# Normalised rows evicted straight into the feed-forward tiles, and another order of VectorE's jobs in an attention plus feed-forward kernel

## The chip, the cores and the metric

The kernel runs on one core of a Trainium2 chip. The metric is the device time of one execution in microseconds; a kernel's time is the median of its runs. The profile is of one execution, taken by the hardware profiler.

## What is computed

Eight batches of 128 tokens with 512 features go through cross attention and a gated feed-forward layer, both with a residual:

```
x = x + attn(layernorm(x), ctx)       # per batch of 128 tokens
x = x + ffn(layernorm(x))             # 1024 tokens in all

attn(q_in, c):  q, k, v = mix(q_in Wq' + bq), mix(c Wk' + bk), mix(c Wv' + bv)
                # 16 heads x 8 dims x 4 copies m; mix adds 0.1 * amp * interference over m
                w = softmax over keys of (q . k / sqrt(8)), for each head and m
                out = (w v) Wo' + bo
ffn(y):         (silu(y Wgate') * (y Wup')) Wdown'      # 512 -> 1376 -> 512
```

Everything is float32. Each matrix operand is split into a high and a low part (H and L, type fp32r), and a product is three matmuls: H x H, H x L and L x H. So each operand that TensorE reads is made by one ScalarE instruction (a copy that rounds, the high part) and one VectorE subtraction (the low part).

## The kernel before

**Steps.** plan() (lines 91 to 153) lays all work of the attention out as jobs at numbered steps, from -2 to 76. Batch b owns the eight steps 8b to 8b + 7 (PAIRS = 8): in step g TensorE computes the scores of one pair of heads (L950), and those of the pair of five steps before a second time, transposed (L959). VectorE finds the maxima of the first (L757, tile mx), which are transposed, put into the stack Qst by a small DMA of GpSimd (job "shift", L546) and so subtracted in the second. ScalarE takes the exponentials (L589) and TensorE multiplies them with the values (L982, tile Vpad) one to some steps later.

**Queues.** Every engine walks through the same steps and, within a step, through the same list of jobs, at[g], in the order of the tuple WITHIN. Each engine does its part of a job: for "proj" (a projection of q, k or v) TensorE does the matmuls (L885, a helper that all products share) and VectorE adds the bias while it moves the result from PSUM to the tile kq (L810). A "stack" job one step later transposes kq on TensorE (L1044); ScalarE and VectorE split the result into kqH and kqL, and SyncE (SP) writes these to a scratch in HBM. "stack_load" reads it back in the layout of the stacks Kst and Qst. The jobs "norm_out" (division of the attention result by its sums, L830 and L833), "oT" (its transpose, split into oTH and oTL, L713), "half_out" and "out" (product with Wo), "resid", "stats2", "norm2" (layer norm of the result), "x2T" (its transpose L1061, split into x2H and x2L) follow for the batch before the last. The q projection of batch b + 1 or b + 3 falls into a step with "norm_out" (step number 4 modulo 8), the k projection into a step with "oT" (0 modulo 8). In WITHIN both stand ahead of "proj".

**Counts.** An engine tells the others of its finished jobs by one counter (dve_done for VectorE, act_done for ScalarE, job_ready for TensorE). A wait is for the counter to reach the job's number, which is its place in that engine's order; DONE (line 197) holds the numbers of VectorE.

**The normalised rows.** The feed-forward layer reads its input from two pairs of tiles, x2[0] for batches 0 to 3 and x2[1] for batches 4 to 7 (each [128, 4, 4, 128], high and low part). Those lie in SBUF where the projection's weights WH and WL of q and the third pair of stacks lie, so they can't be written before the last q projection (step 44) and the last scores. Job "x2T" therefore evicts into x2H and x2L; job "x2" writes both to a scratch in HBM (lines 467 to 471, counter x2_written), and load_x2 (lines 416 to 420) reads them back: batches 0 to 2 in step 45, batch 3 in step 50, and 4 to 7 after the last step.

**Feed-forward.** Blocks of 128 hidden features come in from step 49 on (load_weights, tiles fin, split into gH to dL). Five blocks of the first half are begun within steps 55 to 75; the rest of the 22 follow in a plain loop in which TensorE has the down product of one block and gate and up of another.

Of the kernel before, what the change touches and what calls it, by code (L numbers as in the profile page):

```python
# [11 lines left out]
B, S, D = 8, 128, 512  # L12
H, M, DK = 16, 4, 8
KB = D // P
# [10 lines left out]
PAIRS = H // 2  # L25
# [5 lines left out]
TOK = 512  # L31
KW, QW, VW = range(3)
# [7 lines left out]
def region_last(r):  # L40
# [7 lines left out]
                split_ctx=-5, cin=-4, half_k=-1, proj_k=0, stack_k=1, load_k=3, half_v=5, proj_v=6)  # L48
# [13 lines left out]
          "x2", "stack", "norm_out", "oT", "xT", "x2T", "hl", "ffw", "half", "proj", "half_out", "out",  # L62
          "half_gate", "half_up", "gate", "up")

GATE = ((55, 56), (61, 62), (67,), (70,), (72,))

UP = ((59, 60), (63, 64), (68,), (71,), (74,))
# [2 lines left out]

SPLITS = ((53, 55, 56), (57, 58, 59), (60, 65, 66), (66, 67, 68), (70, 71, 72), (75, 75, 75), (76, 76, 76))

X2_LOADS = (45, 45, 45, 50)


def slot(b):
# [14 lines left out]
def plan():  # L91

    at = {}

    def place(step, *job):
        at.setdefault(max(step, FIRST), []).append(job)

    W = lambda w: [("W", w, k) for k in range(KB)]
    for job in (*W(KW), ("split_ctx", 0), ("norm", 0), ("bias", KW), ("bias", QW), ("xn", 0), ("cin", 0), ("proj", KW, 0),
                ("xT", 0), ("vpad",), ("xin", 0), *W(QW)[:1], ("stack", KW, 0), ("stack_load", KW, 0), *W(QW)[1:],  # L100
                ("split_ctx", 1), ("norm", 1), ("proj", QW, 0), *W(VW)[:1], ("stack", QW, 0), ("stack_load", QW, 0)):
        place(-2, *job)
    for job in (("xn", 1), *W(VW)[1:2], ("bias", VW), *W(VW)[2:3], ("xT", 1), ("xin", 1), *W(VW)[3:], ("cin", 1),
                ("biasT",), ("proj", KW, 1), ("Wo",), ("bias_dot",)):
        place(-1, *job)
    place(1, "bias_out")
    place(2, "proj", VW, 0)
    for b in range(B):
        t = PAIRS * b
        for u in range(GROUPS):  # L110
            place(t + RESULTS["shift"][u], "shift", b, u)
    for b in range(B):
        t = PAIRS * (b - 1)
        if b:
            when = {1: SECOND, 2: THIRD}.get(b, OPERANDS)
            for name in ("norm", "xn", "xT", "xin", "split_ctx", "cin"):
                if name in when:
                    place(t + when[name], name, b)
            for w, name in ((QW, "q"), (KW, "k")):
                if "half_" + name in when:  # L120
                    place(t + when["half_" + name], "half", w, b)
                if "proj_" + name in when:
                    place(t + when["proj_" + name], "proj", w, b)
                place(t + when["stack_" + name], "stack", w, b)
                place(t + when["load_" + name], "stack_load", w, b)
            place(t + when["half_v"], "half", VW, b)
            place(t + when["proj_v"], "proj", VW, b)
        t += PAIRS
        place(t + RESULTS["norm_out_0"], "norm_out", b, 0)
        place(t + RESULTS["norm_out_1"], "norm_out", b, 1)  # L130
        for name in ("xres", "oT", "half_out", "out", "resid", "x1", "stats2", "norm2", "x2T", "x2"):
            if b < B - 1:
                place(t + RESULTS[name], name, b)
            elif name != "half_out":
                place(t + LAST[name], name, b)
    for b, g in enumerate(X2_LOADS):
        place(g, "x2_load", b)
    for j, g in enumerate(LOADS):
        place(g, "ffw_load", j)
    for j, pieces in enumerate(SPLITS):  # L140
        for k, g in enumerate(pieces):
            place(g, "ffw", j, k)
    for n in range(LEAD):
        for name, at_steps in (("gate", GATE[n]), ("up", UP[n])):
            if len(at_steps) > 1:
                place(at_steps[0], "half_" + name, n)
            place(at_steps[-1], name, n)
        place(UP[n][-1] + 1, "h", n)
        place(UP[n][-1] + 1, "hl", n)
    for g, jobs in at.items():  # L150
        if g >= 0:
            jobs.sort(key=lambda j: WITHIN.index(j[0]) if j[0] in WITHIN else len(WITHIN))
    return range(FIRST, max(at) + 1), at


def build(nc, x, ctxT, Wq, Wk, Wv, WoT, bq, bk, bv, bo, mix, WgT, WuT, WdT, out):
    steps, at = plan()
# [27 lines left out]
    def freed(n, up):  # L185
# [6 lines left out]
    every = [j for g in steps for j in at.get(g, [])]  # L192
    by_act = lambda j: j[0] in ON_ACT or j[:2] == ("proj", VW) or j[0] == "bias" and j[1] != VW
    by_dve = lambda j: j == ("bias_out",) or j in JOB and j[0] not in ("shift", "biasT", "bias_dot", "norm_out") and (
        j[:2] != ("proj", VW) and (j[0] != "bias" or j[1] == VW))
    ACTED = {j: n + 1 for n, j in enumerate(j for j in every if by_act(j))}
    DONE = {j: n + 1 for n, j in enumerate(j for j in every if by_dve(j))}

    with ExitStack() as ctx:
        sem = lambda n: ctx.enter_context(nc.semaphore(n))  # L200
# [92 lines left out]
        x2 = [None, None]  # L293
# [43 lines left out]
        def since(eng, s, n):  # L337

            if n > 0:
                eng.wait_ge(s, n)  # L340

        def ended(eng, *j):

            if j[0] == "norm_out":
                eng.wait_ge(on_ready, 3 * j[1] + 1 + 2 * j[2])
            elif j[0] in ("gate", "up"):
                eng.wait_ge((hu_ready, hf_ready)[j[0] == "up"], j[1] + 1)
            elif j[0] == "bias_dot":
                eng.wait_ge(dve_done, DONE[("bias_out",)])
            elif j in DONE:  # L350
                eng.wait_ge(dve_done, DONE[j])
            else:
                eng.wait_ge(act_done, ACTED[j])

# [12 lines left out]
        def multiplied(eng, *j):  # L367

            eng.wait_ge(job_ready, JOB[j] + 1)

        def downs(n):


            return n + 1 + 3 * ((n + 1) // FB)
# [4 lines left out]
        def _(sp):  # L379
# [35 lines left out]

            def load_x2(b):
                half, t = divmod(b, TOK // S)
                sp.wait_ge(x2_written, 32 * (b + 1))
                for p in range(2):
                    sp.dma_start(x2[half][p][:, t, :, :].bitcast(F32), x2d[p, b]).then_inc(x2_in[half], 16)  # L420

# [60 lines left out]
            load_weights(len(SPLITS))  # L482

            sp.wait_ge(b_ready, B * PAIRS)
            for b in range(TOK // S, B):
                load_x2(b)
            for j in range(len(SPLITS) + 1, FB):
                load_weights(j)
# [63 lines left out]
        def _(act):  # L552
            def high(dst, src):

                act.activation(dst, src, ACT.Copy).then_inc(act_done, 1)  # L555
# [24 lines left out]
            for g in steps:  # L580
# [16 lines left out]
                for j in at.get(g, []):  # L597
# [56 lines left out]
                        high(oTH[:, :, :], ps.rearrange("p (k t) -> p k t", k=KB))  # L654
                    if j[0] == "x2T":
                        multiplied(act, *j)

                        since(act, x2_written, 32 * b)
                        high(x2H[:, :, :], ps.rearrange("p (k t) -> p k t", k=KB))
                    if j[0] == "ffw":  # L660
                        _, m, k = j
                        if (m, k) == (0, 0):
# [12 lines left out]
            for n in range(LEAD, 2 * FB):  # L675
                if n == LEAD:

                    ended(act, "x2T", B - 1)
                half_tanh(n)
                split_h_high(n)  # L680
                if len(SPLITS) <= n + 2 < FB:
                    if n + 2 == len(SPLITS):

                        act.wait_ge(x1_written, 16 * B)
                        act.wait_ge(x2_written, 32 * B)
                    for k in range(3):
                        split_weights_high(n + 2, k)

        @block.vector
        def _(dve):  # L690
# [19 lines left out]
            def low(j, dst, src, hi):  # L710

                dve.wait_ge(act_done, ACTED[j])
                return dve.tensor_tensor(dst, src, hi.bitcast(F32), ALU.subtract)  # L713
# [38 lines left out]
            for g in steps:  # L752
                if 0 <= g < B * PAIRS:
# [5 lines left out]
                    if i % 2:  # L759
# [3 lines left out]
                        if q:  # L763
# [2 lines left out]
                        dve.wait_ge(nm_ready, 2 * q + 1)  # L766
                        dve.tensor_tensor(nm[:, 1, :, :], mine, nm[:, 0, :, :].bitcast(F32), ALU.subtract
                                          ).then_inc(nm_ready, 1)
                for j in at.get(g, []):
                    b = j[-1]  # L770
                    n = JOB.get(j)
                    ps = None if n is None else PS[:, BANK[j], :]
# [80 lines left out]
                        dve.tensor_scalar(xn2[:, :], xres[:, :], mv2[:, 0:1], rstd2[:, 0:1],  # L853
                                          ALU.subtract, ALU.mult).then_inc(x2n_ready, 1)
                    if j[0] == "x2T":
                        low(j, x2L[:, :, :], ps.rearrange("p (k t) -> p k t", k=KB), x2H[:, :, :]
                            ).then_inc(dve_done, 1)
                    if j[0] == "ffw":
                        split_weights_low(j[1], j[2])
# [19 lines left out]
        def _(pe):  # L879
# [28 lines left out]
            def gate_or_up(n, up, part=None):  # L908
                half, j = divmod(n, FB)
                mj = min(P, F - j * P)  # L910
                W = ((gH, gL), (uH, uL))[up]
                if part is None or part.start == 0:
                    if freed(n, up):
                        m, v = freed(n, up)
                        pe.wait_ge((hu_ready, hf_ready)[v], m + 1)
                    elif n >= SHARED:
                        pe.wait_ge((max_ready, exp_ready)[GUBANK[n][up] > 1], 2 * B * PAIRS)
                    if not up and j == 0:
                        pe.wait_ge(x2_in[half], 32 * (TOK // S))
                    pe.wait_ge(ffw_low, 3 * j + 1 + up)  # L920
                last = product(PS[0:mj, GUBANK[n][up], :], lambda p, i: W[p][j][:, i * mj:i * mj + mj],
                               lambda p, i: x2[half][p][:, :, i, :], KB, part)
                if part is None or part.stop == KB:
                    last.then_inc((g_ready, u_ready)[up], 1)
# [204 lines left out]
```

## Time and profile before

| | |
|---|---|
| median of 3 runs | 428.53 us (426.28 to 429.58) |
| the profiled execution | 428.6 us, span 426.8 us |
| TensorE matmuls (PE) | 407.0 us busy, 95% |
| VectorE (DVE) | 260.6 us busy, 61% |
| ScalarE (ACT) | 170.1 us busy, 40% |
| DMA | 65.4 MB, mean 153 GB/s |

The last instruction is a VectorE addition behind TensorE's last down product. Before it the chain of waits is TensorE alone, back to 273.28 us, where the steps of the attention end. VectorE's share is uneven: eight to nine tenths in the attention steps, one to three tenths in the feed-forward loop. The DMA engines are busiest in the first 25 us and again from about 179 to 203 us, where the stacks of the last batch, the stored rows and the first feed-forward weights are moved. The granted clock of TensorE is full but for one stretch near 202 us.

### The profile page before, as it was taken

How to read it: one execution, taken by the hardware profiler on the slowest of the kernel's cores; microseconds unless marked ns; L12 is line 12 of the kernel's file. 1: busy time of each engine (PE TensorE's matmuls, PEld its weight loads, DVE VectorE, ACT ScalarE, POOL GpSimd, SP SyncE). 2: the span in 40 equal slices, each digit the busy share in tenths (PEclk: the TensorE clock that was granted, in tenths of full speed). 3: DMA queues.
4: the chain of work that ended last, by engine and by line, in shares of the span. 5: the costliest groups of instructions: out<-in, count | busy, mean ns of one | idle time of the engine just before them, and what ended most of it. 6: DMA issues, size and time to landing. Idle time of an engine off the chain costs nothing. (4 is left out here: it accounts for less than half of the span.)

```text
span 426.8 us, 9139 instructions
## 1 busy us (share of the span) xinstructions
PE 407.0 (95%) x3612; PEld 318.0 (75%) x3612; DVE 260.6 (61%) x518; ACT 170.1 (40%) x374; POOL 56.9 (13%) x97
## 2 busy tenths in 40 slices
PE   8899999999999999997998999999999999999996
PEld 8785767777777767675766778688878888888875
DVE  4675779789889888887798556745323125222212
ACT  3441356555556555554665643424211111111110
POOL 2404222213212212212212100000000000000000
PEclk9999999999999999999999999999999999999999
DMA  9977875765666674699333153593120005000002
GB/s 226 370 224 265 250 250 181 240 186 161 240 208 219 214 221 150 208 346 329 114 108 100 52 167 109 167 342 85 26 74 0 1 2 197 2 0 0 2 0 98
DMA packets 64227, 65.44 MB, mean 153 GB/s; under 512 B 6857, under 2 KB 49865, under 8 KB 62121
## 3 DMA queue, kind: packets, MB, share of 16 engines
q1 hardware_dynamic: 61176, 64.30, 47.2%
q0 software_dynamic: 2048, 0.54, 0.6%
q8 instruction: 29, 0.48, 0.5%
q10 hardware_dynamic: 960, 0.02, 0.1%
q14 instruction: 14, 0.11, 0.1%
HBM read 43.20 MB, written 22.02 MB: 153 GB/s over the span
## 5 line engine op out<-in xcount | busy, mean ns | idle before, releaser
L589 ACT ACTIVATE PT<-PS 128x512 f32<-128x512 f32 x128 | 69.5, 595 | 73.2 <-PE PS L959 71.3
L757 DVE TENSOR_REDUCE mx<-PS 128x4 f32<-128x512 f32 x128 | 82.2, 684 | 21.5 <-PE PS L950 21.3
L546 POOL DMA_DIRECT2D Qst<-nmT x64 | 36.9, 580 | 155.0 <-ACT nmT L555 154.8
L950 PEld LDWEIGHTS PS<-Kst,Qst 24*128 24x128 f32 x512 | 33.7, 187 | 27.1 <-issue 23.8
L734 DVE SCALAR_TENSOR_TENSOR cin<-xin,PS 128x512 f32<-128x512 f32 (+1 forms) x22 | 15.1, 688 | 59.3 <-ACT xin L575 59.2
L950 PE MATMUL PS<-Kst,Qst 24*128 24x128 f32 x512 | 42.7, 285 | 3.6 <-DMA Qst<-nmT 2.3
L959 PE MATMUL PS<-Qst,Kst 26*128 26x128 f32 x512 | 42.7, 285 | 0.0
L575 ACT ACTIVATE xin<-PS 128x512 f32<-128x512 f32 (+1 forms) x22 | 13.2, 598 | 66.3 <-PE PS L885 64.3
L982 PE MATMUL PS<-PT,Vpad 128*32 128x128 f32 x1024 | 38.0, 278 | 0.4 <-ACT reg L596 0.4
L885 PE MATMUL PS<-x2H,gH 128*128 128x512 f32 (+1 forms) x88 | 35.1, 399 | 1.4 <-DVE kq L742 1.1
L959 PEld LDWEIGHTS PS<-Qst,Kst 26*128 26x128 f32 x512 | 33.7, 187 | 1.8 <-issue 1.8
L885 PE MATMUL PS<-x2H,uH 128*128 128x512 f32 (+1 forms) x88 | 34.9, 396 | 0.0
L885 PE MATMUL PS<-x2H,gL 128*128 128x512 f32 (+1 forms) x88 | 34.4, 391 | 0.0
L885 PE MATMUL PS<-x2L,gH 128*128 128x512 f32 (+1 forms) x88 | 34.4, 390 | 0.0
L885 PE MATMUL PS<-x2H,uL 128*128 128x512 f32 (+1 forms) x88 | 34.4, 390 | 0.0
L885 PE MATMUL PS<-x2L,uH 128*128 128x512 f32 (+1 forms) x88 | 34.3, 390 | 0.0
L742 DVE SCALAR_TENSOR_TENSOR kq<-cin,PS 128x512 f32<-128x512 f32 (+1 forms) x22 | 15.1, 686 | 25.2 <-PE PS L885 24.9
L982 PEld LDWEIGHTS PS<-PT,Vpad 128*32 128x32 f32 x1024 | 25.1, 109 | 4.3 <-ACT reg L596 0.7
L885 PE MATMUL PS<-WH,cH 128*128 128x512 f32 x64 | 27.9, 436 | 0.3 <-DVE cL L713 0.3
L885 PE MATMUL PS<-WH,cL 128*128 128x512 f32 x64 | 25.8, 403 | 0.0
L885 PE MATMUL PS<-WL,cH 128*128 128x512 f32 x64 | 25.5, 399 | 0.0
L885 PEld LDWEIGHTS PS<-x2H,gH 128*128 128x128 f32 (+1 forms) x88 | 16.3, 185 | 5.9 <-DVE kq L742 1.4
(125 smaller groups left out, 781.2 us busy)
## 6 DMA issues: line engine op xcount, KB each, us to landing
stack_scratch<-kqH SPq DMA_DIRECT2D x32, 256.0 KB, 3.0
Kst<-stack_scratch SPq DMA_DIRECT2D x8, 1024.0 KB, 5.4
Qst<-stack_scratch SPq DMA_DIRECT2D x8, 1024.0 KB, 5.1
stack_scratch<-kqL SPq DMA_DIRECT2D x16, 256.0 KB, 3.6
fin<-in_WgT_dram SPq DMA_DIRECT2D x10, 256.0 KB, 3.1
fin<-in_WuT_dram SPq DMA_DIRECT2D x10, 256.0 KB, 3.6
fin<-in_WdT_dram SPq DMA_DIRECT2D x10, 256.0 KB, 4.7
cin<-in_ctxT_dram SPq DMA_DIRECT2D x8, 256.0 KB, 5.5
```

Of the source, the lines that this page charges most:

```text
L546: pool.dma_start(Qst[slot(j[1])][RROWS + p:P:SLOT, u, :, :].bitcast(F32), nmT[q % 2][4 * M * p:4 * M * (p + 1), :].bitcast(F32)).then_inc( ...
L575: act.activation(th[0:mj, :], PS[0:mj, GUBANK[n][0], :], ACT.Tanh, scale=0.5).then_inc(th_ready, 1)
L589: act.activation(PT[e % PTN][:, k, :, :], PS[:, 2 + k, :].rearrange("p (c t) -> p c t", c=4), ACT.Exp, scale=DK ** -0.5).then_inc(exp_read ...
L734: dve.scalar_tensor_tensor(out=hu[0:mj, :], in0=th[0:mj, :], scalar=1.0, in1=PS[0:mj, GUBANK[n][0], :], op0=ALU.add, op1=ALU.mult).then_in ...
L742: dve.scalar_tensor_tensor(out=hf[0:mj, :], in0=hu[0:mj, :], scalar=0.5, in1=PS[0:mj, GUBANK[n][1], :], op0=ALU.mult, op1=ALU.mult).then_i ...
L757: dve.tensor_reduce(mx[:, 2 * i + k, :], PS[:, k, :].rearrange("p (m t) -> p m t", m=M), AX.X, ALU.max, negate=True).then_inc(max_ready, 1)
L885: last = pe.matmul(out_, lhs(l, i), rhs(r, i), start=(i == k == 0), stop=(i == n - 1 and k == 2))
L950: last = pe.matmul(PS[:, h, m * S:m * S + S], Q[SLOT * q:SLOT * q + RROWS, u, m, :], K[SLOT * q:SLOT * q + RROWS, u, m, :], start=True, st ...
L959: last = pe.matmul(PS[:, 2 + h, m * S:m * S + S], K[SLOT * q:SLOT * q + SROWS, u, m, :], Q[SLOT * q:SLOT * q + SROWS, u, m, :], start=True ...
L982: last = pe.matmul(PS[32 * m:32 * m + 32, 4, 0:S], Vpad[b % 2][:, h, m, :], PT[v % PTN][:, h % 2, m, :], start=(h % PER == 0), stop=(h == ...
```

## The change

Three things change. The rows of batches 2, 3, 6 and 7 are evicted straight into x2[0] or x2[1] (rows_of), without the write to the scratch and the read back; room_for_rows makes ScalarE wait until the place is free. For this "x2T" of batch 2 moves from step 39 to step 45. Batches 0, 1, 4 and 5 (BOUNCED) go through the scratch as before; the load of batch 1 is in step 46 instead of 45. And in steps 0 to 49 VectorE alone takes its jobs in the order of VECTOR, in which "proj" stands ahead of "norm_out", "oT", "xT" and "x2T". TensorE, ScalarE, GpSimd and SP keep their order.

```diff
+VECTOR = ("norm", "xn", "resid", "stats2", "norm2", "split_ctx", "stack", "ffw", "proj", "up", "norm_out", "oT", "xT", "x2T",
+          "hl", "out", "gate")
+KQ_FIRST = 50
-X2_LOADS = (45, 45, 45, 50)
+X2_LOADS = (45, 46)
+BOUNCED = (0, 1, 4, 5)
+X2T = {2: 45}
...
             if b < B - 1:
-                place(t + RESULTS[name], name, b)
-            elif name != "half_out":
+                if name != "x2" or b in BOUNCED:
+                    place(X2T.get(b, t + RESULTS[name]) if name == "x2T" else t + RESULTS[name], name, b)
+            elif name not in ("half_out", "x2"):
                 place(t + LAST[name], name, b)
...
+    dve_at = {g: sorted(at[g], key=lambda j: VECTOR.index(j[0]) if j[0] in VECTOR else len(VECTOR)) if 0 <= g < KQ_FIRST else at[g]
+              for g in at}
-    DONE = {j: n + 1 for n, j in enumerate(j for j in every if by_dve(j))}
+    DONE = {j: n + 1 for n, j in enumerate(j for g in steps for j in dve_at.get(g, []) if by_dve(j))}
...
+        def rows_of(b, p):
+            if b in BOUNCED:
+                return (x2H, x2L)[p][:, :, :]
+            half, t = divmod(b, TOK // S)
+            return x2[half][p][:, t, :, :]
+
+        def room_for_rows(eng, b):
+            if b in BOUNCED:
+                since(eng, x2_written, 32 * BOUNCED.index(b))
+            elif b < TOK // S:
+                multiplied(eng, "proj", QW, B - 1)
+            else:
+                eng.wait_ge(b_ready, PAIRS * B)
...
-                sp.wait_ge(x2_written, 32 * (b + 1))
+                sp.wait_ge(x2_written, 32 * (BOUNCED.index(b) + 1))
...
-            for b in range(TOK // S, B):
+            for b in (4, 5):
                 load_x2(b)
...
-                        since(act, x2_written, 32 * b)
-                        high(x2H[:, :, :], ps.rearrange("p (k t) -> p k t", k=KB))
+                        room_for_rows(act, b)
+                        high(rows_of(b, 0), ps.rearrange("p (k t) -> p k t", k=KB))
...
-                        act.wait_ge(x2_written, 32 * B)
+                        act.wait_ge(x2_written, 32 * len(BOUNCED))
...
-                for j in at.get(g, []):
+                for j in dve_at.get(g, []):
...
-                        low(j, x2L[:, :, :], ps.rearrange("p (k t) -> p k t", k=KB), x2H[:, :, :]
+                        low(j, rows_of(b, 1), ps.rearrange("p (k t) -> p k t", k=KB), rows_of(b, 0)
...
-                        pe.wait_ge(x2_in[half], 32 * (TOK // S))
+                        pe.wait_ge(x2_in[half], 32 * sum(c // (TOK // S) == half for c in BOUNCED))
+                        for c in range(TOK // S * half, TOK // S * (half + 1)):
+                            if c not in BOUNCED:
+                                ended(pe, "x2T", c)
```

## Rows read from the trace of the kernel before

**Rows 1.** The page, busy us of each engine, share of the span and instructions.

```profile
PE 407.0 (95%) x3612; PEld 318.0 (75%) x3612; DVE 260.6 (61%) x518; ACT 170.1 (40%) x374; POOL 56.9 (13%) x97
```

**Rows 2.** Stretches: start:end, length, busy us by engine, granted clock, DMA share, GB/s.

```profile
95.00:130.00 35.00, 33.49 (x456) 25.06 (x456) 30.89 (x68) 19.48 (x50) 8.46 (x15) 1.00 0.66 208
...
273.00:424.00 151.00, 150.23 (x660) 122.58 (x660) 50.13 (x77) 28.27 (x49) 0.00 (x0) 1.00 0.19 60
```

**Rows 3.** Waits of TensorE: us in total, times, longest us.

```profile
PE PS L1044 <- DVE kq L810: 5.1, 12, 0.7
PE PS L950 <- DMA Qst<-nmT: 2.3, 1, 2.3
```

**Rows 4.** Timeline, q projection: start us, us, engine, line, operation, [idle before], repeated near 175 us.

```profile
96.68 0.40 PE L885 MATMUL PS<-WH,xTL 128*128 128x512 f32 x1
...
97.28 0.46 DVE L830 RECIPROCAL rec<-PS 128x48 f32<-128x48 f32 x1
...
98.25 0.68 DVE L810 TENSOR_TENSOR kq<-PS,bias 128x512 f32<-128x512 f32 x1
...
98.85 1.28 DVE L757 TENSOR_REDUCE mx<-PS 128x4 f32<-128x512 f32 x2
...
99.08 0.63 PE L1044 MATMUL PS<-ident,kq 128*128 128x128 f32 x4 [0.61 <-DVE kq L810]
...
101.04 0.33 PE L950 MATMUL PS<-Kst,Qst 24*128 24x128 f32 x2
...
175.80 0.41 PE L1044 MATMUL PS<-ident,kq 128*128 128x128 f32 x2 [0.60 <-DVE kq L810]
```

**Rows 5.** Timeline of a step with the k projection and oT.

```profile
109.97 0.69 DVE L713 TENSOR_TENSOR oTL<-PS,oTH 128x512 fp32r<-128x512 f32 x1 [0.34 <-ACT oTH L555]
...
110.30 0.40 PE L885 MATMUL PS<-WH,cL 128*128 128x512 f32 x1
...
110.73 0.69 DVE L810 TENSOR_TENSOR kq<-PS,bias 128x512 f32<-128x512 f32 x1
...
111.34 1.28 DVE L757 TENSOR_REDUCE mx<-PS 128x4 f32<-128x512 f32 x2
...
111.57 0.63 PE L1044 MATMUL PS<-ident,kq 128*128 128x128 f32 x4 [0.28 <-DVE kq L810]
...
111.95 0.48 PE L885 MATMUL PS<-WH,oTH 128*128 128x512 f32 x1
...
113.51 0.33 PE L950 MATMUL PS<-Kst,Qst 24*128 24x128 f32 x2
```

**Rows 6.** Timeline around TensorE's longest wait in the steps, 192 to 207 us.

```profile
192.66 1.13 POOL L546 DMA_DIRECT2D Qst<-nmT  x2 [5.20 <-ACT nmT L555]
...
194.92 0.32 SPq L454 DMA_DIRECT2D Kst<-stack_scratch  x1
...
196.07 1.29 DVE L757 TENSOR_REDUCE mx<-PS 128x4 f32<-128x512 f32 x2 [0.34 <-PE PS L950]
...
198.78 0.56 DVE L833 TENSOR_TENSOR on<-PS,rec 128x384 f32<-128x384 f32 x1
...
198.97 0.33 PE L950 MATMUL PS<-Kst,Qst 24*128 24x128 f32 x2 [2.29 <-DMA Qst<-nmT]
...
201.52 0.69 DVE L718 TENSOR_TENSOR gL<-fin,gH 128x512 fp32r<-128x512 f32 x1
...
206.01 0.33 PE L950 MATMUL PS<-Kst,Qst 24*128 24x128 f32 x2
```

**Rows 7.** Landings of L546 issued at 192.66 and 193.23, and at 218.5 and 219.1.

```profile
DMA to landing us min/median/max: 3.4/4.5/5.7
...
DMA to landing us min/median/max: 1.7/1.7/1.7
```

**Rows 8.** Two stretches, columns as in rows 2.

```profile
191.00:194.00 3.00, 3.00 (x55) 2.19 (x51) 2.41 (x4) 1.38 (x5) 1.13 (x2) 1.00 1.00 273
...
200.00:206.00 6.00, 6.00 (x53) 3.89 (x45) 3.74 (x8) 2.87 (x8) 0.24 (x1) 0.72 0.69 224
```

## The prediction

> **What bounds the kernel now.** I read the page's busy times first [rows 1]: TensorE is busy for 407.0 of 426.8 us, so the change can only give back idle time of TensorE, or time in which it ran at a lower clock. The table by stretches comes next [rows 2]: from 273 us on TensorE works 150.2 of 151 us, so nothing is to be had in the last 154 us, and the reads and writes dropped there are hidden by it. In a typical stretch of the attention steps (95 to 130 us) TensorE is idle 1.5 of 35 us, and VectorE is at 30.9 of 35, nearly a second bound. Third, the waits of TensorE [rows 3]: the two that the change can reach are the transposes of kq behind its eviction (5.1 us in 12 waits) and a single wait of 2.3 us for the small transfer of the shifts into Qst.
>
> **The profiled execution against the runs.** The sum is made against the profiled execution, 428.6 us, with a span of 426.8. The median of the three runs is 428.53, so the same forecast holds for both.
>
> **Part 1, projection of q evicted first (steps with "proj" of q and "norm_out").** The view is the timeline of one such step [rows 4]. TensorE finishes the projection at 96.68 + 0.40 = 97.08. VectorE, done with stats2, starts the reciprocal of norm_out at 97.28, then its product, and only at 98.25 the eviction, which ends at 98.93. TensorE starts the transposes at 99.08 after 0.61 us of idleness, so it could have started at 98.47. In the new order stats2 still comes first, so the eviction would run from about 97.3 to 98.0 and release TensorE 0.15 later (the lag from 98.93 to 99.08), at about 98.2: before 98.47, so the whole 0.61 goes. norm_out is done later by 0.7, and nothing waits for it before the next step. The sum of the three instructions is the same, so the search for the maxima still starts at 98.85 and ends at 98.85 + 1.28 = 100.13. TensorE's next scores, 101.04 now, would be due at 100.43: a margin of 0.3. Such a stall stands in four steps, from the one at 99.08 to the one at 175.80 (0.60 to 0.62 each). **Worth: 4 x 0.61 = -2.45 us.** Bounds: 0, if the margin of 0.3 is used up and VectorE is the bound, to -2.45. I take the upper one, as VectorE has idle time ahead of the maxima one step later.
>
> The other seven waits are of 0.28 us. The sum of all is 0.69 (one at an early step that has no norm_out) + 2.45 + 7 x 0.28 = 5.1, which is the row.
>
> **Part 2, projection of k evicted first (steps with "oT").** The timeline of such a step [rows 5] shows that the eviction has nothing to gain: the last product ends at 110.30 + 0.40 = 110.70 and the eviction starts at 110.73, with oTL (109.97 to 110.66) fitting exactly into VectorE's wait for it. In the new order VectorE stands idle in that gap and does oTL behind the eviction, from about 111.34 to 112.03. Two things wait behind it. The half output product, which now starts at 111.95, needs oTL: it would start at 112.03 + 0.15 = 112.18, a loss of 0.23. The maxima of the next step start at 111.95 instead of 111.34 and end at 113.23; the scores that need them start at 113.51 now and 113.74 then, so they are still in time, by half a microsecond. The writes of kqL leave SP's queue up to 0.6 later, with the load behind them; the stacks are needed several steps on. Five steps are of this kind (the transposes at 86.00, 111.57, 137.12, 162.70 and 188.29). **Worth: 5 x 0.23 = +1.15 us.** Bounds: 0, if the product's first matmuls hide it, to 5 x 0.61 = +3.05, if the maxima pass their delay on. I take the one worked out from the starts of the same step.
>
> **Part 3, x2T of batch 2 moved from step 39 to step 45.** It issues four transposes, one ScalarE eviction and one VectorE subtraction in another step, where TensorE is no less bound; its two DMA writes and two reads vanish. It waits for the last q projection (step 44), which TensorE has done before in its own order, so neither ScalarE nor what is queued behind it stands still. The next norm2 (step 46) needs xn2 free, and comes later in order. Worth 0; in step 45 VectorE's added 0.69 us has at least 0.6 us of idleness behind it. Eviction into a wider tile costs what it cost before: the same 128x512 elements. The waits for room of batches 6 and 7 (last scores done) are met some steps before.
>
> **Part 4, transfers removed.** Of eight writes and eight reads of 256 KB, six lie between 180 and 195 us, where the DMA engines are full: the reads of batches 2 and 3 and the writes of batch 3. They are 1.57 MB, at the 273 GB/s of such a stretch [rows 8] 5.8 us of work. There lies the wait of 2.29 us [rows 6]: the shift's transfer is issued at 192.66 (the second of the pair at 193.23) and the scores of that step start at 198.97, so TensorE stood from 196.68. The pair landed after 3.4 and 5.7 us while the engines were at a share of 1.00, against 1.7 us at another time with light traffic [rows 7, 8]. With the backlog gone I take 2.9 to 3.8 us for the second: it lands by 197.0. But then the maxima are late next: VectorE's pair from 196.07 ends at 197.36, so the scores start at 197.41, not at 196.68. Gain of the wait: 198.97 - 197.41 = 1.56.
>
> Behind the stall TensorE was busy from 200 to 206 us, but with a mean granted clock of 0.72 [rows 8]: 6.0 x 0.28 = 1.7 us lost at the lower level of 1.2 GHz. The engine had been idle 2.29 us just before; with 0.7 idle I take the clock as held at 2.4 GHz. Not all of that comes back: TensorE's own work from the scores at 198.97 to those two steps on, at 206.01, is 7.04 - 1.7 = 5.34 us, which from 197.41 leads to 202.75. VectorE is held by its list of step 52 until `on` ends at 199.34, whatever the scores do; then come maxima (1.28), two small copies (about 0.4 with their gaps), the split of the first weights (0.69, now at 201.52) and the next maxima (1.28), to 203.0, and 0.05 to the scores: 0.3 lost, and I put it at 0.4. After these steps VectorE has room. **Worth: -1.56 - 1.7 + 0.4 = -2.9 us.** Bounds: 0 (the transfer is no earlier) and -4.0 (all of the 2.29 and of the clock).
>
> The Trainium skill (DMA: Bandwidth & Descriptors, "Queues, rings and completion order") says that each DMA engine serves the queues it has work for in turn, packet by packet. By this rule the shift's transfer, the only one on its queue, never stands behind SP's backlog, and the sum would be without part 4; the landings of 1.7 against 5.7 us speak against it, though not against a transfer that is slowed by any full engine.
>
> **Sum:** -2.45 + 1.15 + 0 - 2.9 = -4.2, so 428.6 - 4.2 = **424.4 us**.
>
> **The cases.**
> - A, the forecast: 424.4, from 423.3 to 426. Chance 0.50.
> - B, the shift's transfer is late all the same: the load of Kst (1 MB, now at 194.92) follows as soon as SP is free of the two reads, and weights are loaded ahead of it, so the engines are as full from 193 to 198 as before. The wait and the low clock stay: 428.6 - 2.45 + 1.15 = 427.3. For it: the share is 1.00 from 191 to 194, before most of those reads; against it: the backlog from 179 us is gone. Chance 0.17. This is also what the rule of the skill gives.
> - C, the losses of parts 2 and 4 hide: 428.6 - 2.45 - 1.56 - 1.7 = 422.9. For it: product starts are pipelined, and VectorE has gaps. Chance 0.20.
> - D, slower: VectorE's new idle gap in the k steps (0.73 us, from 109.97 to the eviction) is not made good before the next maxima, because VectorE is at 88% in this stage. Place: the maxima behind oTL. Price: up to 0.61 in each of five steps, +3.05, with part 1 giving nothing for the same reason and the transfer still late, 431.7; and if such a new idle time lets the clock fall once more (1.7), 433.4. It decides once the maxima end later than 113.51, that is if they slip by 0.9 us; I find 0.61. Chance 0.08.
> - E, the change moves nothing that TensorE waits for (the evictions end up behind the same instruction by order of the counts): 428.6. Chance 0.05.
>
> A difference of 1% (4.3 us) is about what a measurement of this kernel can tell from no change; the bound is 424.2. Case C is beyond it, and somewhat under half of A (0.22 of 0.50). Faster by over 1%: 0.20 + 0.22 = 0.42. Slower: 0.04 (the dearer half of D). Within 1%: 0.54. The range runs from 422.4 (C with a little more) to 427.6 (B); A alone spans 423.3 to 426.
>
> **What would show it.** Part 1: no wait over 0.1 us of the kq transposes in the steps at 99.08 to 175.80; if it stays, the maxima or stats2 are what is late. Part 2: the half output product with a wait for oTL of about 0.2 us, five times; an idle VectorE ahead of the k evictions. If instead the scores wait for the maxima in the step after, it is D. Part 4: the wait for the shift's transfer gone, a wait of up to 0.7 us for the maxima in its place, and a granted clock of 1.00 through 190 to 210. If the wait for the transfer is there with over 1.5 us, it is B. The forecast is wrong altogether if the last stage, after 273 us now, is longer or shorter than its 151 us.

## The result, and the profile after

The changed kernel takes 426.48 us (median of 20 runs, 424.34 to 427.98), the kernel before 428.88 beside it; the ratio is 0.995, with a 95% interval of 0.9931 to 0.9968. It is faster, by 2.1 to 2.4 us, where 4.2 were forecast: inside the recorded range (422.4 to 427.6), but above the 426 at which case A ends. Yet the profiled execution took 424.46 us, 0.1 from the forecast. Both are true: this execution is one of the quarter in which TensorE kept its full clock, and it was luck that the profiler took one of these. The profile comes first, then why it is not the typical run.

Busy time of each engine, with its share of the span, on the page of the changed kernel:

```profile
PE 406.5 (96%) x3612; PEld 317.4 (75%) x3612; DVE 259.5 (61%) x518; ACT 170.0 (40%) x374; POOL 56.8 (13%) x97
```

The waits of TensorE in it (us in total, times, longest):

```profile
PE PS L1074 <- DVE kq L837: 2.6, 8, 0.7
...
PE PS L980 <- DMA Qst<-nmT: 1.1, 1, 1.1
```

The first line answers to the first of [rows 3]: of the twelve waits the four of 0.61 are gone, and 0.69 + 7 x 0.28 = 2.65 are left. The second line is the wait for the shift's transfer, which was 2.3 us in the kernel before. The last stage is as it was, again 150.2 us of TensorE's work in 151 (compare [rows 2]):

```profile
269.00:420.00 151.00, 150.20 (x660) 122.55 (x660) 50.15 (x77) 28.18 (x49) 0.00 (x0) 1.00 0.16 51
```

The step of [rows 4] in the timeline after (start, us, engine, line, operation):

```profile
97.66 0.68 DVE L837 TENSOR_TENSOR kq<-PS,bias 128x512 f32<-128x512 f32 x1
...
98.25 0.45 DVE L857 RECIPROCAL rec<-PS 128x48 f32<-128x48 f32 x1
...
98.77 0.66 PE L1074 MATMUL PS<-ident,kq 128*128 128x128 f32 x4
...
99.21 1.28 DVE L784 TENSOR_REDUCE mx<-PS 128x4 f32<-128x512 f32 x2
```

The eviction now stands ahead of the reciprocal, and the transposes have no wait in front of them. The maxima follow the same chain of VectorE work as before. The step of [rows 5] after:

```profile
110.45 0.69 DVE L837 TENSOR_TENSOR kq<-PS,bias 128x512 f32<-128x512 f32 x1 [1.10 <-PE PS L912]
...
111.06 0.68 DVE L740 TENSOR_TENSOR oTL<-PS,oTH 128x512 fp32r<-128x512 f32 x1
...
111.29 0.63 PE L1074 MATMUL PS<-ident,kq 128*128 128x128 f32 x4 [0.28 <-DVE kq L837]
...
111.85 0.47 PE L912 MATMUL PS<-WH,oTH 128*128 128x512 f32 x1
```

VectorE stands idle for 1.10 us ahead of the k eviction, the transposes still wait their 0.28, and the half output product starts 0.56 us after them (0.38 before, 111.57 to 111.95): a loss of 0.18 in each of five steps, with nothing won.

Around the shift's transfer, the counterpart of [rows 6] and [rows 7] (first the timeline, then the landing of the pair issued at 191.20 and 191.76):

```profile
196.28 0.32 PE L980 MATMUL PS<-Kst,Qst 24*128 24x128 f32 x2 [1.05 <-DMA Qst<-nmT]
```

```profile
DMA to landing us min/median/max: 3.5/4.0/4.4
```

Two stretches show what the removed transfers did (columns as in [rows 2]; the last two numbers are the DMA share and GB/s). First 186 to 188 us in the kernel before, then in the changed one, then 190 to 192 us in the changed one:

```profile
186.00:188.00 2.00, 2.00 (x23) 1.33 (x21) 1.24 (x2) 0.64 (x2) 1.13 (x2) 1.00 0.99 380
```

```profile
186.00:188.00 2.00, 1.72 (x23) 1.34 (x20) 2.00 (x4) 1.53 (x3) 0.00 (x0) 1.00 0.05 13
...
190.00:192.00 2.00, 2.00 (x27) 1.28 (x15) 1.41 (x4) 0.91 (x4) 0.80 (x2) 1.00 0.99 250
```

The backlog is gone at 186 us, but the engines are full again when the shift's transfer is issued at 191.20: SP issues the writes of the last k stack from 188.08 us on and three weight transfers from 189.77 on.

### The profile page after: what moved, and what is told of

It reads as the page before. It is cut to its first block and busy times, and to the rows that moved or that the text cites. A ratio compares the mean times of both kernels' runs of the same rounds, so it can differ in the third digit from the quotient of the medians.

```text
span 422.7 us, 9125 instructions
## 1 busy us (share of the span) xinstructions
PE 406.5 (96%) x3612; PEld 317.4 (75%) x3612; DVE 259.5 (61%) x518; ACT 170.0 (40%) x374; POOL 56.8 (13%) x97
```

## The experiments

Each run's record has its mean granted clock. Sorted by it, the executions of one kernel fall in groups that differ by 1 to 2.5 us. A mean near 1.00 is an execution without a stretch at 1.2 GHz; one stretch of 3.4 us, as in the profile of before, lowers it to 0.994 to 0.996; two to 0.990 to 0.992 (in both profiles with such a mean, those of runs 9 and 12, they follow each other without a gap). The table has seven of the kernels, with every run whose clock is on record; for the 20 runs of the kernel before beside the first result it is not. Each entry is the number of runs and their median in us:

| kernel | all | 0.998 to 1.00 | 0.994 to 0.996 | 0.990 to 0.992 |
|---|---|---|---|---|
| before | 95 | 28, 426.3 | 27, 428.0 | 38, 429.8 |
| changed kernel | 32 | 8, 424.7 | 20, 426.6 | 4, 427.5 |
| order alone | 12 | 4, 424.5 | 5, 426.4 | 2, 427.4 |
| rows alone | 12 | 1, 425.7 | 5, 428.2 | 6, 429.6 |
| q order and rows | 12 | 3, 423.6 | 5, 425.9 | 2, 427.3 |
| changed, work put into the wait | 7 | 7, 425.0 | 0 | 0 |
| before, work put into the wait | 12 | 12, 426.7 | 0 | 0 |

(Five runs at 0.987 are in the first column alone. One of them was profiled, in run 2: two stretches lie at the shift's wait and a third from 44.1 to 47.6 us, so that wait is not the only place where the clock falls.) My first theory after the result was that the forecast's term for the clock, 1.7 us, had been earned in the profiled execution but not in most others. The rival was that the gain had been lost elsewhere.

**1. The kernel before once more.** No edit.

> The kernel before once more, for the granted clock of each of its runs. Theory 1 (the step on the clock failed: the changed kernel still runs stretches at the lower clock in most of its runs, 15 of 20 had a mean clock under 1.00, and they are 1 to 3.5 us longer than the five at 1.00): the kernel before has about the same share of such runs, nearly all under 1.00, and a median of 428 to 429.5. Theory 2 (the clock was cleared as forecast and the gain was lost elsewhere): its runs are spread over the clock like those of the changed kernel but the two differ by 4 us at equal clock nowhere; the runs at 1.00, if there are any, are below 425.5.

428.67 us, ratio 1.0017 (0.9989 to 1.0045), which also shows how far the same kernel differs from itself. Three of its 12 runs had kept the clock. With the runs of before shown beside all the experiments it is 28 of 95; the changed kernel kept it in 8 of 32. So the change did not make full-clock executions more frequent. At full clock the two differ by 426.3 - 424.7 = 1.6 us, not by 4. So the clock term is what fell, and of the gain counted for the wait little is seen either.

**2. The order alone.** The tuple VECTOR, dve_at and the counts DONE, in the kernel before:

```diff
+    dve_at = {g: sorted(at[g], key=lambda j: VECTOR.index(j[0]) if j[0] in VECTOR else len(VECTOR)) if 0 <= g < KQ_FIRST else at[g]
+              for g in at}
...
-                for j in at.get(g, []):
+                for j in dve_at.get(g, []):
```

> Only the order of VectorE's jobs in steps 0 to 49 is changed; rows go through the scratch as before. Theory 1: in its profile the q transposes lose four waits of 0.61 us and the half output product comes 0.18 us later in five steps, so the last stage starts 1.5 us earlier for equal clock; ratio 0.996 to 0.998. Rival (the order frees TensorE only to wait longer for the shift's transfer at 199 us, as the DMA traffic has its own pace): the wait there grows from 2.3 to 3.5 or more and the ratio is 0.999 to 1.002.

426.06 us, ratio 0.9955 (0.9928 to 0.9982), at full clock 424.5. That is the gain of the whole change, a little more than the theory's 0.996 to 0.998. The rival's longer wait isn't there (1.9 us in its profile).

**3. The rows alone.**

```diff
-KQ_FIRST = 50
+KQ_FIRST = 0
```

> Only the rows are evicted directly; VectorE keeps its old order. Theory 1: the wait for the shift's transfer falls from 2.3 to about 1 us, the clock still falls in most runs, ratio 0.996 to 0.999. Theory 2 (the rows are what cleared the clock): most runs at a mean clock of 1.00 and a ratio of 0.992 to 0.994, so that the loss lies in the order.

428.86 us, ratio 1.002 (0.9994 to 1.0046): nothing. The wait in its profile fell less than expected:

```profile
PE PS L980 <- DMA Qst<-nmT: 1.8, 1, 1.8
```

and in the stretch behind it the clock (third number from the end) was down as in the kernel before, though the DMA share (0.82, against 1.03) and the rate (274 GB/s, against 346) were lower:

```profile
196.00:204.00 8.00, 6.19 (x82) 4.34 (x77) 5.66 (x13) 3.21 (x8) 1.70 (x3) 0.79 0.82 274
```

Both expectations were off: no gain of time could be found, and one of 12 runs kept the clock. The rows did speed up another pair of the shift, issued at 186.4 us: it landed after 2.1 and 2.5 us, against 4.8 and 6.0 in the kernel before. But TensorE doesn't wait for that pair in either.

**4. The q order without the k order,** with the rows.

```diff
-    dve_at = {g: sorted(at[g], key=lambda j: VECTOR.index(j[0]) if j[0] in VECTOR else len(VECTOR)) if 0 <= g < KQ_FIRST else at[g]
-              for g in at}
+    dve_at = {g: sorted(at[g], key=lambda j: VECTOR.index(j[0]) if j[0] in VECTOR else len(VECTOR))
+              if 0 <= g < KQ_FIRST and g % PAIRS else at[g] for g in at}
```

> The changed kernel, but in steps with a number divisible by 8 VectorE keeps the old order (oTL ahead of the eviction of the k projection). The new order there gains nothing and costs 0.18 us in each of five steps by the profile: 0.9 us faster than the changed kernel at equal clock, ratio against the kernel before 0.991 to 0.995. Rival: the gap of 0.18 us is taken back at the next scores, and the time is that of the changed kernel, 0.995.

426.15 us, ratio 0.9959 (0.9928 to 0.9989), above the range that I gave it: only 3 of 12 runs kept the clock. At equal clock it is 423.6 against 424.7 and 425.9 against 426.6, so 0.7 to 1.1 us faster, with three to five runs each (in the third group 0.2, with two). The profile is more exact. The half output product starts 0.38 us after the transposes again, VectorE has no gap, and the last stage starts at 268.25 us instead of 269.18:

```profile
111.20 0.63 PE L1074 MATMUL PS<-ident,kq 128*128 128x128 f32 x4 [0.28 <-DVE kq L837]
...
111.58 0.48 PE L912 MATMUL PS<-WH,oTH 128*128 128x512 f32 x1
```

**5. The changed kernel once more,** for a second profile.

> The changed kernel once more, beside the three below and for a second profile. Its runs should again spread over the mean granted clock: about a quarter at 1.00 with 424.5 us, the rest under it and 1 to 3.5 us longer. If its share at 1.00 is about that of the kernel before (13 of 47 so far), the step on the clock in the prediction is wrong for most runs, whatever the one profile shows.

426.24 us, ratio 0.9949 (0.9921 to 0.9977), 3 of 12 at full clock; the profiled execution took 427.16. It is the pair to the first profile, and it shows what differs between two executions. The wait is back, and the transfer of the same pair landed later:

```profile
197.53 0.33 PE L980 MATMUL PS<-Kst,Qst 24*128 24x128 f32 x2 [2.26 <-DMA Qst<-nmT]
```

```profile
DMA to landing us min/median/max: 3.5/4.6/5.6
```

The stretch from 196 to 204 us, first in this execution and then in the first profile of the same kernel (the clock is the third number from the end):

```profile
196.00:204.00 8.00, 6.47 (x75) 4.80 (x76) 5.42 (x13) 3.12 (x8) 1.70 (x3) 0.79 0.62 208
```

```profile
196.00:204.00 8.00, 7.68 (x124) 5.77 (x124) 6.90 (x16) 5.13 (x14) 2.88 (x5) 1.00 0.72 242
```

Up to step 52 the two run nearly alike (the pair is issued at 191.20 and at 191.25, the three weight transfers 0.05 us later, Kst 0.1 later). Then the second of the pair lands 1.2 us later, and the lower clock follows. The maxima of that step show what the wait itself is worth, first in the first profile, then in this one:

```profile
197.80 1.28 DVE L784 TENSOR_REDUCE mx<-PS 128x4 f32<-128x512 f32 x2
```

```profile
198.27 1.29 DVE L784 TENSOR_REDUCE mx<-PS 128x4 f32<-128x512 f32 x2 [0.35 <-PE PS L980]
```

The wait of 1.2 us less brings 0.47, because VectorE is at norm_out until then. From there to the last stage (269.18 and 271.84) it is 71.38 against 73.57 us, 2.2 more in the execution with the stretch at 1.2 GHz. The granted clock itself accounts for 8 x 0.21 = 1.7 of it; where the other 0.5 went was not traced.

**6. Work put into the wait, changed kernel.** The transposes of norm_out of batch 5 in step 52 are repeated:

```diff
-                        for r in range(*((0, RC), (RC, REG))[c]):
+                        for r in [*range(*((0, RC), (RC, REG))[c])] * (3 if (b, c) == (5, 0) else 1):
```

> The changed kernel with the four transposes of norm_out of batch 5 (step 52) done three times over, the same values in the same place, so that TensorE works for 0.9 us of the time in which it waits for the shift's transfer in step 53. Theory 1a (this wait is what lets the clock fall in most runs): over half of the runs at a mean clock of 1.00 and a median of 424.5 to 425. Rival 1b (the clock falls from other places in the run, or from the scarce work of steps 50 to 53 in any case): the share at 1.00 stays near a quarter, median 426 to 427.

425.04 us, ratio 0.9916 (0.9886 to 0.9946). All seven runs kept the clock (0.999 or 1.00), where 8 of 32 did without the added work. So in most runs it is this wait that lets the clock fall, not the steps around it in any case. TensorE does 0.9 us more work and the kernel is 1.2 us faster in the same call.

**7. The same in the kernel before,** four times over.

> The kernel before with the same transposes done four times over (1.3 us of work in the wait of 2.3 to 2.6 us). Theory 1a: more runs at 1.00 than the 13 of 47 of the kernel before, median 426 to 427, ratio 0.994 to 0.997. Rival 1b: no change, ratio 0.998 to 1.002.

426.65 us, ratio 0.9958 (0.9936 to 0.998). All 12 runs are at 0.998 or more. Repeated transposes alone gain as much as the whole change did. The profile has no wait for the transfer left; that for the maxima takes its place, 2.1 us in three waits.

**8. Weights loaded later,** q order and rows:

```diff
-LOADS = (49, 52, 57, 60, 67, 69, 73)
+LOADS = (51, 54, 57, 60, 67, 69, 73)
-SPLITS = ((53, 55, 56), (57, 58, 59), (60, 65, 66), (66, 67, 68), (70, 71, 72), (75, 75, 75), (76, 76, 76))
+SPLITS = ((54, 55, 56), (57, 58, 59), (60, 65, 66), (66, 67, 68), (70, 71, 72), (75, 75, 75), (76, 76, 76))
```

> The kernel of the q order alone with direct rows, and the first two sets of feed-forward weights loaded in steps 51 and 54 instead of 49 and 52 (first split in step 54 instead of 53). The shift's transfer issued in step 50 then meets only the stack traffic. Theory 2a (the transfer is late because of what SP issues around it): it lands within 3 us, the wait for it is gone, TensorE waits for the maxima instead for about 0.7 us, and the time at a clock of 1.00 stays near 423.6, since VectorE's list of step 52 holds the next maxima until norm_out is done; median lower only if the clock falls less often. Rival 2b (the transfer itself was the bound of these steps): 0.7 us or more faster at equal clock, 422.8.

424.23 us, ratio 0.9905 (0.987 to 0.994), the best of all, and 2.0 us under the changed kernel in the same call. Five of six runs kept the clock, with 424.05, so 2b's 422.8 is out. That is no faster than the 423.6 of run 4 at full clock, as 2a has it: the gain is that the clock falls less often. The pair issued at 190.33 lands sooner, after 3.3 us at most (2a said 3) where the profile of run 4 had 4.4, and TensorE waits for the maxima instead. The DMA share from 190 to 194 us is 0.6 here.

```profile
DMA to landing us min/median/max: 1.7/2.5/3.3
```

```profile
PE PS L980 <- DVE mx L784: 2.2, 4, 0.7
```

**9. Weights later, kernel before.** The same edit in the kernel before.

> The kernel before with nothing changed but the first two sets of feed-forward weights loaded in steps 51 and 54 (first split in step 54). Rows still go through the scratch. Theory 2a (the transfer of the shift is late because of the weights and Kst that SP issues around it): the second of the pair lands in under 4.5 us, the wait goes to the maxima (0.7 us), the clock holds in most runs, ratio 0.993 to 0.997. Rival 2c (the 1.57 MB of the rows matter as well): it lands in 5 us or more, the clock falls as before, ratio 0.998 to 1.001.

428.56 us, ratio 0.9986 (0.9958 to 1.0014). Neither side was right: the pair landed after 3.3 and 4.7 us, not 5.7, and the wait fell to 1.4 us, but six of 12 runs still lost the clock, and those that kept it took 426.6, 0.3 more than in the table, which six runs can't tell from nothing.

**10. Weights later and the q order, rows through the scratch.** It differs from run 8 by the direct rows alone.

> The q order alone and the later loads, rows through the scratch as in the kernel before; it differs from the fastest kernel so far (0.9905) by the direct rows alone. If these are worth nothing (the theory after the run of the rows alone at 1.002), the ratio is again 0.989 to 0.992; if they are what lets the clock hold there, it is 0.993 to 0.996.

424.75 us, ratio 0.9911 (0.9876 to 0.9946), against 0.9905: with six runs each no difference in time can be told. But in the profile the second of the pair lands after 4.8 us, with a wait of 1.5, and half of its runs are at 0.995 to 0.996, where run 8 had one of six under 0.998. If the direct rows have a worth, it is here, with the weights out of the way: in the profiles the rows alone left the landing at 5.2 us and the later weights alone at 4.7 and 4.8, and only both together brought it to 3.3. That is one profile, and the times don't confirm it.

**11. Work put into the wait, q order and rows.** The edit of run 6 on the kernel of run 4.

> The q order, direct rows, loads where they were, and the norm_out transposes of step 52 done three times. Theory 1a: all runs at or near 1.00, median 423.6 to 424.4 (the time of the q order at full clock, up to 0.5 more for the added work), ratio 0.988 to 0.991. Rival 1b: under half of the runs at 1.00, ratio 0.993 or more.

424.48 us, ratio 0.9912 (0.9876 to 0.9948); six of seven runs kept the clock, nearly as theory 1a has it, and the kernel of run 4 had kept it in three of 12.

**12. Kst loaded one step later,** changed kernel.

```diff
-                place(t + when["load_" + name], "stack_load", w, b)
+                place(t + when["load_" + name] + ((w, b) == (KW, B - 1)), "stack_load", w, b)
```

> The changed kernel with the load of Kst for the last batch one step later (52 instead of 51), so that this 1 MB no longer follows 1.3 us behind the shift's transfer. Theory B (the rows' reads left room that the load of Kst filled at once): the second of the pair lands in 4.0 us or less, the wait is under 0.9 us or for the maxima, most runs at 1.00, ratio 0.990 to 0.993. Rival (the three weight transfers issued from 189.8 to 192 us are what delays it): it lands in 4.5 us or more in the profile and the clock falls in half of the runs or more, ratio 0.994 to 0.996.

427.39 us, ratio 0.9973 (0.995 to 0.9997), no better than the changed kernel's 0.995, and in the group with one stretch 427.2 against 426.6. The pair lands after 3.6 and 4.8 us, TensorE waits 1.4 for it, and none of the 12 runs kept the clock. So theory B falls: with Kst later the pair lands no sooner than the 4.4 to 5.6 us of the changed kernel. The rival, the weights issued ahead of it, is what run 8 points to; run 9 shows that they are not all of it. Why this edit made the kernel no faster at all, with its waits for the maxima at 1.9 us, stays open.

## Why the prediction was wrong

**The step that failed** is part 4, the removed transfers, put at -2.9 us. It has three terms. (a) "With the backlog gone ... it lands by 197.0": in two profiles of the changed kernel the second of the pair landed after 4.4 and 5.6 us (5.7 before), not 2.9 to 3.8. The backlog did go (a DMA share of 0.05 from 186 to 188 us, 0.99 before), but it was not what the transfer met. Of the six removed transfers two, the reads of batch 3 at 193.77 and 194.25, had been issued behind the shift's pair, and the last of the other four had landed at about 192.7, when the pair was issued. The writes of the last k stack and three weight transfers of 256 KB, issued from 188.1 us on, stayed and filled the engines again. (b) The wait was counted as 1.56 less 0.4; the pair of profiles shows 0.47 for 1.2 us. The limit that I had seen, VectorE's list of step 52, takes more of it. At equal clock, where the sum without the clock comes to 2.5 us, the kernels differ by 1.6 at full clock. (c) "With 0.7 idle I take the clock as held": the clock was held in the one profile (wait 1.05) and not in the other (2.26), and over all runs in 25% of them, against 29% before. The rows alone have the ratio 1.002 (0.9994 to 1.0046), so part 4 as a whole was worth about nothing.

**Where I went wrong in the reasoning.** I took both numbers, the wait and the clock, from one execution, 428.6 us, as if they were the kernel's. They differ from one execution to the next. The median of three hid this, as the profiled execution was close to it; but the fastest of the three, 426.28, was 2.3 us or more below the others, about the size of one stretch at the lower clock, and no case of mine spoke of it. With the clock left out the sum would have been 428.6 - 2.5 = 426.1, beside the measured 426.5. That it is so near is luck in part, as its 1.2 us for the wait are not found over the runs either, and a change in how often the clock falls fills their place. The profiled execution, for its part, follows the sum: it is 1.6 us ahead at the last k transposes (188.29 to 186.67) and gains 2.5 more up to the last stage. So what part 4 forecast does happen, but only in a quarter of the runs, and the clock was kept as often before the change.

**Part 1** (-2.45) held step by step: four waits gone, margin enough, the maxima not later.

**Part 2** (+1.15) held in kind and was a little smaller: 0.18 instead of 0.23 in each of five steps, 0.9 us, as the order that leaves them out confirms (0.93 in the profiles). Case D, in which the maxima pass the delay on, did not come.

Together they give -2.45 + 0.9 = -1.55; at equal clock the two kernels differ by 1.4 to 1.6 us in the first two groups of the table, and by 2.3 in the third, which has only four runs of the changed kernel. The rest of the median's difference, 0.5 to 0.8 us, is a shift from two stretches to one (38 of 95 runs before, 4 of 32 after). The order alone shows the same shift (2 of 12), so I don't ascribe it to the rows; what does it is not shown.

**Part 3** (0) held: the last batch's steps come 1.6 us earlier with it, as parts 1 and 2 say (the last k transposes), so the move of x2T cost nothing that can be seen.

**Case B** had the outcome nearly right (427.3, with the wait and the clock as before) and the chance far too low, 0.17. Of the two causes that it named, the load of Kst found no support in run 12; the weights ahead of the transfer stand, by the one profile of run 8. The Trainium skill's rule (DMA: Bandwidth & Descriptors, "Queues, rings and completion order"), that an engine serves its queues in turn, gave the same outcome. The runs agree only in part: what the rows put on SP's queue made no difference in time, but moving the weights, on the same queue, shortened the landing from 4.4 us (run 4) to 3.3 (run 8).

## What to carry to other kernels

Before a stall or a stretch at the lower clock goes into a sum, look at how the runs spread: a term of 2 us that comes and goes between executions is worth its share of them, and two profiles of one kernel tell more of it than one. Sort timed runs by their mean granted clock and compare kernels within a group; a difference of 1.6 us can then be seen although the groups themselves lie nearly 2 us apart. Where a short wait brings the clock down, work of TensorE inside the wait, even useless work, can be worth more than a shorter wait. A reordering paid here only where the profile had shown the work ready and waiting.

## What the runs showed of the hardware

TensorE's clock fell to 1.2 GHz for 3.4 us, or twice that, in each of the eight profiles in which the wait for the shift's transfer was 1.35 to 2.6 us. It began between 1.1 us before the end of the wait and 1.8 us after it, and lasted twice as long in the three in which it began inside the wait (runs 2, 9 and 12). In the six in which TensorE stood at most 1.07 us ahead of those scores it kept 2.4 GHz at this place. The profile of run 2 has one more stretch, from 44.1 to 47.6 us, behind waits of 0.49 and 0.69 us: TensorE was busy 4.8 of the 6 us from 38 to 44, against 5.3 in the first profile of the changed kernel, where the clock held. The unprofiled runs can't be looked at, so how often the wait is what brings it down is known only from the added work: 25 of 26 runs kept the clock with it (runs 6, 7 and 11), against 44 of 163 in the five kernels of the table without it. A transfer of 8 KB on GpSimd's queue landed after 1.7 us in light traffic [rows 7], and after 4.4 or 5.6 in two executions of the same kernel at the same point, with SP's transfers ahead of it issued at the same times within 0.1 us.
